# Attention with SwiGLU: q and k stored in DRAM as whole rows of a unit, the first stores reordered, and the first maxima split in one go

**Profile.** How to read it: one execution, slowest core, us unless ns; L and a number is a source line. 1 busy time by engine, 2 the same in 40 slices (tenths; PEclk the granted TensorE clock), 3 DMA queues, 4 the chain that set the end, 5 groups by cost and what they waited for, 6 DMA issues and landing times.

```text
span 784.9 us, 13872 instructions
## 1 busy us (share of the span) xinstructions
PE 726.7 (93%) x4856; PEld 214.7 (27%) x4856; DVE 698.8 (89%) x1284; ACT 618.0 (79%) x1267; POOL 214.6 (27%) x349
## 2 busy tenths in 40 slices
PE   3496999999999999999999999999999999999996
PEld 1221222222222222222222222222222222222352
DVE  6578899999999999999999999999999999999731
ACT  1432788889897988888897979888888889798874
POOL 3228127374650211203030302112030303021210
PEclk9677799999999999999999999999999999999998
DMA  6200212103020111111010101111110101010020
GB/s 217 82 19 29 74 32 68 36 20 84 4 79 22 32 32 32 33 32 32 22 42 6 45 14 33 30 32 32 32 32 22 42 7 49 11 32 2 1 78 30
DMA packets 29204, 30.43 MB, mean 39 GB/s; under 512 B 6672, under 2 KB 21264, under 8 KB 29008
## 3 DMA queue, kind: packets, MB, share of 16 engines
q1 hardware_dynamic: 27552, 25.05, 11.3%
q0 software_dynamic: 720, 2.36, 1.1%
q10 hardware_dynamic: 864, 2.15, 0.8%
HBM read 23.12 MB, written 6.03 MB: 37 GB/s over the span
## 4 chain that ended last, share of the span: by engine, by line
PE 73%; DVE 16%; ACT 5%; issue 2%; DMA 2%; SPq 1%; ACTq 0%; DVEq 0%
PE acc_ps L932 28%; PE banks L846 18%; DVE mx L698 13%; PE banks L863 10%; PE banks L937 8%; ACT probs L538 5%; PE banks L951 3%; PE banks L943 2%; DMA y_all<-in_x 1%; PE banks L968 1%; PE banks L822 1%; PE banks L816 1%; DVE y_all L745 1%; DVE row_max L704 0%; PE banks L959 0%
## 5 line engine op out<-in xcount | busy, mean ns | idle before, releaser
L698 DVE TENSOR_REDUCE mx<-banks 128x1 f32<-128x512 f32 x1024 | 638.1, 683 | 41.8 <-PE banks L846 39.8
L538 ACT ACTIVATE probs<-banks 128x512 f32<-128x512 f32 x1024 | 549.8, 605 | 102.2 <-PE banks L863 98.0
L863 PE MATMUL banks<-qc,kc 51*128 51x512 bf16 x1024 | 305.7, 384 | 15.5 <-ACT probs L538 10.5
L846 PE MATMUL banks<-ka,qa 48*128 48x512 bf16 x1024 | 302.1, 388 | 14.4 <-DVE mx L698 7.2
L932 PE MATMUL acc_ps<-probs,v_grp 128*32 128x512 f32 x2048 | 273.3, 606 | 0.0
L846 PEld LDWEIGHTS banks<-ka,qa 48*128 48x128 bf16 x1024 | 68.8, 94 | 309.1 <-DVE mx L698 239.1
L426 POOL TENSOR_TENSOR neg_max<-row_max,nought 128x16 bf16<-128x16 f32 x31 | 6.8, 219 | 311.8 <-DVE row_max L704 311.8
L863 PEld LDWEIGHTS banks<-qc,kc 51*128 51x128 bf16 x1024 | 66.3, 94 | 55.3 <-ACT probs L538 52.5
L937 PE MATMUL banks<-xn_T,w_ffn 128*128 128x256 f32 x192 | 67.1, 431 | 0.0
L932 PEld LDWEIGHTS acc_ps<-probs,v_grp 128*32 128x32 f32 x2048 | 40.4, 108 | 81.0 <-ACT probs L538 51.3
L469 POOL TENSOR_TENSOR gated<-gu 128x256 f32<-128x256 f32 x48 | 35.1, 732 | 57.5 <-ACT gu L595 57.5
(11 more groups left out here) (93 smaller groups left out, 312.0 us busy)
## 6 DMA issues: line engine op xcount, KB each, us to landing
qa<-q_parts SPq DMA_DIRECT2D x32, 96.0 KB
qc<-q_parts SPq DMA_DIRECT2D x64, 48.0 KB
q_parts<-part POOLq DMA_DIRECT2D x9, 256.0 KB, 4.2
y_all<-in_x SPq DMA_DIRECT2D x4, 512.0 KB, 12.0
qa<-q_parts SPq DMA_DIRECT2D x32, 64.0 KB
qc<-q_parts SPq DMA_DIRECT2D x64, 32.0 KB
out<-y_all SPq DMA_DIRECT2D x8, 256.0 KB, 2.3
ka<-k_parts SPq DMA_DIRECT2D x32, 48.0 KB
```

The source lines that it names most:

```text
L538: nc.scalar.activation(probs[:, s % SLOTS, j, :], banks[:, score_bank(G * s + j), :], ACT.Exp, scale=SCALE).then_inc(exp_done, 1)
L698: nc.vector.tensor_reduce(out=mx[:, h, col, k:k + 1], in_=ps, op=ALU.max, axis=AX.X).then_inc(max_done, 1)
L846: nc.tensor.matmul(ps, qa[par][rows, j // 2, t * P:(t + 1) * P], ka[par][rows, k * W:(k + 1) * W], start=True, stop=True).then_inc(a_ready, 1)
L863: nc.tensor.matmul(banks[:, score_bank(u), :], kc[par][rows, kt * P:(kt + 1) * P], qc[par][rows, h, j // 2, :], start=True, stop=True).the ...
```

**Timings so far.**

| what | value |
|---|---|
| time, median of 3 runs | 787.25 us (785.67 to 789.65) |
| the profiled execution: time, span | 786.75 us, 784.9 us |
| TensorE / VectorE / ScalarE / GpSimd busy | 93% / 89% / 79% / 27% |
| 23 to 37 us: TensorE busy, granted clock | 6.23 us, 0.62 |
| 37 to 84 us: TensorE and VectorE busy, granted clock | 38.95 and 37.66 us, 0.72 |
| 130 to 177 us: TensorE and VectorE busy, granted clock | 45.64 and 44.95 us, 1.00 |

**Computes.**

```python
xn = _layernorm(x, axis=-1)
# attention on xn, all biases and weights given
q = q * cos + rotate_half(q) * sin
k = k * cos + rotate_half(k) * sin
k = jnp.repeat(k, G, axis=2)
v = jnp.repeat(v, G, axis=2)
scores = jnp.einsum('bthd,bshd->btsh', q, k) * scale
probs = jax.nn.softmax(scores, axis=2)
context = jnp.einsum('btsh,bshd->bthd', probs, v).reshape(b, t, DIM)
attn = context @ Wo.T + bo
# feed-forward on xn
h = jax.nn.silu(gate) * up
ffn = jnp.einsum('bsh,dh->bsd', h, wd)
out = x + attn + ffn
```

**Patch.** In DRAM, q and k are now laid out as the six blocks of a unit's 48 rows (a part that is needed in several rows is stored several times), so one DMA loads what three loaded; each store is issued for every block, twice as many as before. SyncE stores each part of k of the first slot when that part is ready, GpSimd's queue stores group 0's q, and SyncE stores the q of groups 1 and 2 after group 0's loads. The second slot's stores move behind the start of group 0. VectorE does the four steps of the first split of maxima back to back instead of one after each following maximum, and the transpose of these maxima comes four units earlier. GpSimd copies the values of groups 0 and 1 first and starts to split the second slot only after that split of the maxima; that slot's raw values get a buffer of their own, so that ScalarE's exponentials need not wait for them. With the six blocks, `later` also issues six stores for each later batch.

```diff
-TERMS = ((0, 3), (24, 2), (40, 1))
-MAX_ROW = 48
+
+BLOCKS = ((0, 1), (0, 0), (0, 2), (1, 0), (1, 1), (2, 0))
+MAX_ROW = len(BLOCKS) * HD
...
-NEG_BEHIND = HU + 5
+NEG_BEHIND = HU + 1
...
-    q_parts = nc.dram_tensor("q_parts", (NG, G, PARTS, HD, T), BF16, kind="Internal").ap()
-    k_parts = nc.dram_tensor("k_parts", (NG, PARTS, HD, T), BF16, kind="Internal").ap()
+    q_rows = nc.dram_tensor("q_rows", (NG, G, len(BLOCKS), HD, T), BF16, kind="Internal").ap()
+    k_rows = nc.dram_tensor("k_rows", (NG, len(BLOCKS), HD, T), BF16, kind="Internal").ap()
...
-        raw = [probs[:, 1, :, :].rearrange("p (n a) c -> p n (a c)", n=2),
+        raw = [sb("raw0", [P, 2, T])[:, :, :],
...
-                    for c, (row, n) in enumerate(TERMS):
-                        sp.dma_start(k_buf[e * E_ROWS + row:e * E_ROWS + row + n * HD, :],
-                                     k_parts[g, c, :, :].unsqueeze(0).to_broadcast([n, HD, T])).then_inc(loaded, 16)
+                    sp.dma_start(k_buf[e * E_ROWS:e * E_ROWS + MAX_ROW, :],
+                                 k_rows[g].rearrange("b d t -> (b d) t")).then_inc(loaded, 16)
 
             def load_q(g, q_buf, loaded):
 
                 for e in range(2):
-                    heads = q_parts[g].rearrange("(a e) n d t -> e (n d) a t", e=2)[e]
-                    for row, n in TERMS:
-                        rows = slice(e * E_ROWS + row, e * E_ROWS + row + n * HD)
-                        q_rows = heads[0:n * HD, :, :]
-                        if q_buf in qa:
-                            sp.dma_start(q_buf[rows, :, :], q_rows).then_inc(loaded, 16)
-                        else:
-                            for h in range(NH):
-                                sp.dma_start(q_buf[rows, h, :, :],
-                                             q_rows[:, :, h * W:(h + 1) * W]).then_inc(loaded, 16)
+                    heads = q_rows[g].rearrange("(a e) b d t -> e (b d) a t", e=2)[e]
+                    rows = slice(e * E_ROWS, e * E_ROWS + MAX_ROW)
+                    if q_buf in qa:
+                        sp.dma_start(q_buf[rows, :, :], heads).then_inc(loaded, 16)
+                    else:
+                        for h in range(NH):
+                            sp.dma_start(q_buf[rows, h, :, :], heads[:, :, h * W:(h + 1) * W]).then_inc(loaded, 16)
...
+            def store_k(g, rows, slot, n, stored):
+
+                for i, (c, _) in enumerate(BLOCKS):
+                    if c == n:
+                        sp.dma_start(k_rows[g, i, :, :], part[rows, slot, n, :]).then_inc(stored, 16)
+
+            def store_q(g, rows, slot, n, stored):
+
+                for i, (_, c) in enumerate(BLOCKS):
+                    if c == n:
+                        sp.dma_start(q_rows[g, :, i, :, :].rearrange("g j d t -> (g j) d t"),
+                                     part[rows, slot, n, :]).then_inc(stored, 16)
+
+            ready = (part_hi, part_mid, part_lo)
             for n in range(PARTS):
-                sp.dma_start(k_parts[0:KV, n, :, :], part[Q_ROWS:P, 0, n, :]).then_inc(k_stored[0], 16)
+                sp.wait_ge(ready[n], 2)
+                store_k(slice(0, KV), slice(Q_ROWS, P), 0, n, k_stored[0])
+            sp.wait_ge(k_stored[0], BLOCK_DMAS)
+            load_k(0, ka[0], qa_loaded[0])
+            sp.wait_ge(q_first, BLOCK_DMAS)
+            load_q(0, qa[0], qa_loaded[0])
+            sp.wait_ge(ones_set, 4)
+            load_parts(0, qc[0], kc[0], qc_loaded[0])
             for n in range(PARTS):
-                sp.dma_start(q_parts[0:KV - 1, :, n, :, :].rearrange("g j d t -> (g j) d t"),
-                             part[0:Q_ROWS, 0, n, :]).then_inc(q_stored_too[0], 16)
-            sp.wait_ge(ones_set, 4)
-            sp.wait_ge(k_stored[0], 16 * PARTS)
-            load_k(0, ka[0], qa_loaded[0])
-            sp.wait_ge(q_stored_too[0], 16 * PARTS)
-            load_q(0, qa[0], qa_loaded[0])
-            load_parts(0, qc[0], kc[0], qc_loaded[0])
+                store_q(slice(1, KV - 1), slice(G * HD, Q_ROWS), 0, n, q_stored_too[0])
+            sp.wait_ge(q_stored_too[0], BLOCK_DMAS)
+            load_parts(1, qa[1], ka[1], qa_loaded[1])
             load_neg(0, 0, 0)
-            sp.wait_ge(q_step, Q_STEPS)
-            for n in range(PARTS):
-                sp.dma_start(k_parts[KV:NG, n, :, :], part[P - Q_ROWS:P, 1, n, :]).then_inc(k_stored[1], 16)
-            for n in range(PARTS):
-                sp.dma_start(q_parts[KV - 1, :, n, :, :], part[0:P - Q_ROWS, 1, n, :]).then_inc(q_stored_too[1], 16)
-            sp.wait_ge(k_stored[1], 16 * PARTS)
-            sp.wait_ge(q_stored_too[1], 16 * PARTS)
-            load_parts(1, qa[1], ka[1], qa_loaded[1])
-
             def group(g, par, left):
                 if left > 1:
                     sp.wait_ge(pv_done, STEPS * g + SLOTS)
                     load_parts(g + 1, qc[1 - par], kc[1 - par], qc_loaded[1 - par])
                 load_neg(g, 1, par)
+                if g == 0:
+                    sp.wait_ge(q_step, Q_STEPS)
+                    for n in range(PARTS):
+                        store_k(slice(KV, NG), slice(P - Q_ROWS, P), 1, n, k_stored[1])
+                        store_q(slice(KV - 1, KV), slice(0, P - Q_ROWS), 1, n, q_stored_too[1])
+                if g == 1:
+                    sp.wait_ge(k_stored[1], BLOCK_DMAS)
+                    sp.wait_ge(q_stored_too[1], BLOCK_DMAS)
                 if left > 2:
...
-            for b, n in ((1, 2), (2, 3)):
-                pool.wait_ge(rstd_done, n)
-                normalise(pool, nc.gpsimd, b, xn_done_pool)
+            pool.wait_ge(rstd_done, 2)
+            normalise(pool, nc.gpsimd, 1, xn_done_pool)
+            for n, made in enumerate((part_hi, part_mid, part_lo)):
+                pool.wait_ge(made, 2)
+                for i, (_, c) in enumerate(BLOCKS):
+                    if c == n:
+                        pool.dma_start(q_rows[0:1, :, i, :, :].rearrange("g j d t -> (g j) d t"),
+                                       part[0:G * HD, 0, n, :]).then_inc(q_first, 16)
+            pool.wait_ge(rstd_done, 3)
+            normalise(pool, nc.gpsimd, 2, xn_done_pool)
...
-            split_later(0)
 
             def copy_v(g, par):
                 nc.gpsimd.tensor_copy(v_grp[par][:, :, 0:HD], v_all[:, :, g, :]).then_inc(v_grp_done, 1)
@@ -445,6 +465,8 @@
             pool.wait_ge(v_done, 1)
             copy_v(0, 0)
             copy_v(1, 1)
+            pool.wait_ge(neg_step, NEG)
+            split_later(0)
...
             def later(b):
                 split_later(b)
-                for n in range(PARTS):
-                    pool.dma_start(q_parts[b * KV:(b + 1) * KV, :, n, :, :].rearrange("g j d t -> (g j) d t"),
+                for i, (_, n) in enumerate(BLOCKS):
+                    pool.dma_start(q_rows[b * KV:(b + 1) * KV, :, i, :, :].rearrange("g j d t -> (g j) d t"),
                                    part[:, (b + 1) % 2, n, :]).then_inc(q_dma, 16)
-                pool.wait_ge(q_dma, 16 * PARTS * b)
+                pool.wait_ge(q_dma, BLOCK_DMAS * b)
...
-                    if (i, n) == (PROJECTED[-1], 1):
+                    if (i, n) == (PROJECTED[-1], 0):
                         copy_neg(0, 0, first_bank(NEG_BEHIND + 1))
                     copy_later(i, n)
...
-            act.wait_ge(q_step, Q_STEPS)
             exps(0, 1, range(G))
...
                 if a == HU - 1:
                     reduce_max(0, a, first_bank(first_slot(a)))
                     max_rows(0, 0)
+                    for step in range(NEG):
+                        split_first(step)
                 else:
                     reduce_max(0, a, first_bank(first_slot(a)))
-                    if 0 <= a - HU < NEG:
-                        split_first(a - HU)
```

More of the change, by code:

```diff
@@ L236, in attention_swiglu @@
         k_stored = sems("k_stored")
+        q_first = sem("q_first")
         q_stored_too = sems("q_stored_too")
@@ L276, in attention_swiglu @@
         Q_STEPS = 7
-        DMAS = 16 * 2 * 2 * PARTS
-        DMAS_C = 16 * 2 * (NH + 1) * PARTS
+        DMAS = 16 * 2 * 2
+        DMAS_C = 16 * 2 * (NH + 1)
+        BLOCK_DMAS = 16 * len(BLOCKS)
         block = ctx.enter_context(nc.Block())
@@ L335, in load_neg @@
                                  neg_max_T[e * NEG_ROWS:(e + 1) * NEG_ROWS, :]).then_inc(neg_loaded, 16)
-            sp.wait_ge(part_lo, 2)
-            for n in range(PARTS):
-                sp.dma_start(k_parts[0:KV, n, :, :], part[Q_ROWS:P, 0, n, :]).then_inc(k_stored[0], 16)
-            for n in range(PARTS):
-                sp.dma_start(q_parts[0:KV - 1, :, n, :, :].rearrange("g j d t -> (g j) d t"),
-                             part[0:Q_ROWS, 0, n, :]).then_inc(q_stored_too[0], 16)
-            sp.wait_ge(ones_set, 4)
@@ L402, in split_later @@
                 if i in (1, 2):
-                    pool.wait_ge(k_stored[i - 1], 16 * PARTS)
-                    pool.wait_ge(q_stored_too[i - 1], 16 * PARTS)
```

(3 more changed lines are left out.)

**Effect.** New time over old: 0.9853, so faster.

The changed kernel takes 774.22 us (median of 4 runs, 772.97 to 775.68) where the kernel before takes 786.46 us (median of 4; the three runs known to the forecast had 787.25). The ratio is 0.9853, with a 95% interval of 0.9829 to 0.9876. The span of the profiled execution falls from 784.9 to 773.9 us, by 11.0 us; the medians lie 12.2 us apart.

A forecast was written before the change was run, and what follows sets the result against it. TensorE was taken as busy some 45 of every 47 us from about 84 us, so only the opening could gain. Start minus 3.8, split minus 5.2, clock minus 2.5, stores plus 2: minus 9.5 us, 777.7 us, range 771.5 to 784.

The forecast's parts named there:

- the 5.2 us of the split: First split of maxima on VectorE, 62.62 to 72.09 us: with GpSimd waiting, about 1.5 instead of 6.7 us, minus 5.2 us.
- The start: Opening stores and loads of q and k: TensorE's first maximum matmul near 33 us instead of 36.84, minus 3.8 us.
- the 2 us that the doubled stores should cost: GpSimd's later-batch stores, six instead of three: split held back 2 to 4 us in three groups, plus 2 us in all.
- the 2.5 us of the clock: TensorE behind the first split: no longer idling, its low clock (projections 2.07 versus 1.12 us) mostly goes, minus 2.5 us.

**Why the prediction was right, and where its steps were not.**

The forecast of 777.7 us (771.5 to 784) held: 774.22 us was measured, 1.5% below the kernel before (ratio 0.9853, 0.9829 to 0.9876). Of its terms only the 5.2 us of the split came as forecast. The start gave less than its 3.8 us, the 2 us that the doubled stores should cost did not come, the 2.5 us of the clock came back in some executions and not in others, and one condition was missing. That the sum came this close is in part luck: the errors point in opposite directions.

**The main cause is the first split of the maxima, together with the load that has to be early for it.** VectorE needs five operations on 16 elements per partition there. In the kernel before they took 0.57 to 2.25 us each while GpSimd computed, in the changed kernel, where GpSimd waits until they are done, 0.17 or 0.18 us. Without the four reductions that ran among them, the stretch shrank from 6.75 to 1.23 us: 5.5 us, where the forecast had 5.2. The forecast gave GpSimd's computing as the reason, and that was shown: with GpSimd's order alone put back, the kernel took 780.97 us (ratio 0.9932 instead of 0.9853, so GpSimd's waiting is worth 0.8% of the time and all the rest of the change 0.7%), and three of VectorE's operations again stood up to 2.10 us and ended 0.03 us after the GpSimd instruction beside them. With VectorE's order alone put back, steps among the reductions again, they stayed at 0.17 us and the time at 775.30 us. What helps is GpSimd's waiting; that the steps stand back to back brings nothing that can be measured.

The Trainium skill, in "SBUF — State Buffer", section "Who interferes with whom", says that a VectorE operation with two inputs in SBUF contends with a GpSimd instruction that reads SBUF, that a cast can contend when it runs in a two-port mode, that the later one blocks until the first has ended, and that on this chip tensor_reduce never contends. The traces agree: the row maximum, the subtractions and the casts stood until a GpSimd instruction of 1.0 to 2.3 us had ended, and the reductions took 0.68 us beside it as without it. In which mode the casts ran, no run shows.

**The missing condition: the gain counts only if group 1's operands come earlier too.** The forecast counted the split's gain as if nothing later could hold it. With the split's new order put alone into the kernel before, the time was 785.02 us (ratio 0.9998, 0.9984 to 1.0012): the whole gain was given back, since TensorE, there earlier, stood 3.77 us for group 1's q, whose load stood on SyncE behind a store that waited for GpSimd, and then ran at its low clock. With that load moved ahead of the store as well, and still the old layout, it was 777.46 us (ratio 0.9903, 0.9884 to 0.9921). So about two thirds of the whole gain (1.0% of 1.5%) is the split's order and this load's; the new layout and the new stores are the rest. What the early load is worth without the split's order, no run shows.

**The start, minus 3.8 us, was too large by about 1 us.** The first maximum's matmul came at 33.39 us where the forecast said 33 and the kernel before had 36.84. Of the 3.45 us, 0.4 lies ahead of the change (the high part, the first that is stored, was ready 0.4 us sooner in that execution), so 3.0 us are left. From the high part to this matmul the four kernels with the changed opening took 12.7 to 13.3 us and the three with the old one 15.5 to 15.8, which puts the term at 2.2 to 3.0 us. With SyncE storing group 0's q again it was 14.1 us.

**The clock behind the split, minus 2.5 us: its size is open.** The forecast expected most of the low clock to go once the gap was closed. In the changed kernel's trace little went: from the end of the split to the next row maximum it took 23.3 us before and 25.6 us after, with four reductions (2.7 us) more in it, so 0.4 us gained. That trace has two low spells. The first follows the 0.76 us for which the five operations, back to back, leave TensorE without work; its next projection took 2.01 us instead of 1.12, at a granted clock of 0.58. But the same idle time of 0.75 or 0.76 us stands in all five kernels with this order of the split, and in three of them the next projection took 1.12 or 1.13 us: with group 0's q stored by SyncE, with the old layout and the early load, and with the later batches' q stored twice. By the same sum those three gained 2.1, 2.7 and 2.1 us, and the other two, the changed kernel and the one with the split's new order alone, 0.4 and 0.3 us. Here are the idle time and the next projection, first in the changed kernel, then in the kernel with group 0's q stored by SyncE:

```profile
59.76 0.23 PE L872 MATMUL banks<-ident,neg_max 128*96 128x128 bf16 x1 [0.76 <-DVE neg_max L750]
...
60.58 2.01 PE L837 MATMUL banks<-xn_T,wf_sb 128*128 128x512 f32 x2
```

```profile
61.59 0.23 PE L868 MATMUL banks<-ident,neg_max 128*96 128x128 bf16 x1 [0.75 <-DVE neg_max L746]
...
62.42 1.12 PE L833 MATMUL banks<-xn_T,wf_sb 128*128 128x512 f32 x2
```

The second low spell came in all five, 3.7 to 6.8 us at 0.51 to 0.56, and also in the kernel with the steps among the reductions, which has no such idle time (68.2 to 75.5 us at 0.55). It begins with the second pass of group 0, behind single units at VectorE's pace, and the forecast did not have it.

**The doubled stores, plus 2 us, cost nothing.** The forecast had GpSimd's split held back 2 to 4 us in three groups, and part of it reaching TensorE. From its first issue to the next work of GpSimd the store took 7.7, 7.7 and 7.5 us instead of 6.1, 5.9 and 7.1, so 0.4 to 1.9 us more. In the first of these groups it was 1.6 us, and the kernel before had 1.6 us between that split and TensorE's transpose. Groups last 43.0 us as before. With the later batches' q stored twice the kernel took 800.13 us in its one run: GpSimd was held 15.2 us longer in all, TensorE waited 15.2 us for its split, and the groups became 23.7 us longer. The slack is gone, and every further microsecond there comes out whole, with the low clock on top.

In the two traces 0.4 (ahead of the change) + 3.0 (start) + 0.8 (from there to the row maximum of the first half) + 5.5 (split) + 0.4 (behind it) makes 10.1 of the 10.2 us gained by the row maximum of the second half. It is kept to the last groups; another 0.8 us appear behind the last row maximum. Neither of the two 0.8 us is the change's, by the other traces. The stretch from the first maximum's matmul to the row maximum of the first half took 24.8 to 25.0 us in five kernels and 25.7 to 25.8 in three, and the stretch behind the last row maximum 43.2 to 43.3 us in five and 44.0 to 44.2 in three; both times there are kernels with the old and with the new layout on either side.

**What to carry to other kernels.**

A tiny operation of one engine can be held for the whole length of another engine's instruction, and it then shows as a long busy time and not as a wait: look for operations of few elements with times like those of the neighbour, whose ends fall together. When a stretch is shortened, follow each load that the next stage needs back to what its queue waits for; work put off to make room, here GpSimd's split of the second slot, can hold that load and take the whole gain back. Before a cost is put on a stage with interleaved work, read the slack between the producer's end and the consumer's start from the trace. And before a difference of 1 or 2 us between two traces is given to a change, look at the same stretch in other kernels whose code there is the same.

**What the runs showed of the hardware.**

A cast of 16 elements per partition on VectorE took from 0.16 to 2.25 us, by what GpSimd was doing; a reduction of 512 elements from PSUM took 0.68 us in both cases. An idle time of TensorE of 0.75 or 0.76 us, after a stretch at the full clock, was followed by work at half the clock in two kernels (projections of 2.01 and 1.87 us) and by work at the full clock in three (1.12 or 1.13 us), so this idle time alone did not decide it. Waits of about 5 us and the low clock behind them cost together about one and a half times the wait: three waits of 15.2 us in all made three groups 23.7 us longer.
